# A spectral mixer on eight cores: ScalarE's sum of the next image's magnitudes moved ahead of two of its copies

### Which function is being tuned?

```python
xs = jnp.fft.rfft2(xf32, axes=(1, 2)).reshape(B, H, Wm, NUM_HEADS, BLOCK)   # x is (4, 128, 128, 768)
o1r = relu(einsum('bxyhi,hio->bxyho', xr, w1[0]) - einsum('bxyhi,hio->bxyho', xi, w1[1]) + b1[0])
o1i = relu(einsum('bxyhi,hio->bxyho', xi, w1[0]) + einsum('bxyhi,hio->bxyho', xr, w1[1]) + b1[1])
o2r = einsum('bxyho,hoi->bxyhi', o1r, w2[0]) - einsum('bxyho,hoi->bxyhi', o1i, w2[1]) + b2[0]
o2i = einsum('bxyho,hoi->bxyhi', o1i, w2[0]) + einsum('bxyho,hoi->bxyhi', o1r, w2[1]) + b2[1]
out_c = softshrink(o2r, 0.01) + 1j * softshrink(o2i, 0.01)
out = jnp.fft.irfft2(out_c.reshape(B, H, Wm, C), s=(H, W), axes=(1, 2)) + x
```

### What was edited?

In each slot that has one, `sum_x` is issued right behind `shrink_above`, ahead of `copy_b`, `split_z` and `relu`, where it was the last of the slot. Nothing is added or taken away, and every wait stays with its instruction.

```diff
                 for k in range(-1, NCH):
                     if k >= 1:
                         shrink_above(n, k - 1)
+                    for q in sums_at(k):
+                        if n + 1 < IMAGES:
+                            sum_x(n + 1, q)
                     if k + 3 < NCH:
                         copy_b(n, k + 3)
                     if k == -1 and n == 0:
@@
                     if k + 3 >= NCH and k < LAST:
                         split_z(n, k - 1)
-                    for q in sums_at(k):
-                        if n + 1 < IMAGES:
-                            sum_x(n + 1, q)
                 more = n + 1 < IMAGES
```

### What does the profiler show before the change?

The page is one execution under the profiler, slowest core; times in us unless marked ns, Lnnn a source line. Parts: engine busy times, 40 slices in busy tenths (PEclk is TensorE's granted clock), DMA queues, the critical chain, the costliest instruction groups (busy, mean ns, idle before and its releaser), DMA issues.

```text
span 605.6 us, 16280 instructions; the slowest of 8 cores (599.5 to 605.6 us)
## 1 busy us (share of the span) xinstructions
PE 559.7 (92%) x6270; PEld 482.0 (80%) x6270; DVE 514.7 (85%) x1011; ACT 444.3 (73%) x832; POOL 377.7 (62%) x488
## 2 busy tenths in 40 slices
PE   5979999999998899989999699998999889999795
PEld 4967888779997677769999488777999767887694
DVE  1666898899996698989999589998999869998897
ACT  4655888877776688887878388888777647777684
POOL 4018777714569777750557967771356987784297
PEclk9999999999998999999999999999999989999899
DMA  8944444202774444530677444442377411111055
GB/s 234 267 129 107 129 135 138 70 12 99 235 239 137 139 137 140 155 108 10 214 232 238 122 137 141 142 139 69 123 225 245 151 35 36 37 34 28 36 193 192
DMA packets 53433, 81.58 MB, mean 135 GB/s; under 512 B 11142, under 2 KB 25580, under 8 KB 53356
## 3 DMA queue, kind: packets, MB, share of 16 engines
q1 hardware_dynamic: 53200, 80.46, 43.4%
q10 hardware_dynamic: 156, 0.07, 0.1%
HBM read 45.08 MB, written 25.17 MB: 116 GB/s over the span
## 4 chain that ended last, share of the span: by engine, by line
PE 58%; DVE 13%; ACT 11%; POOL 7%; issue 4%; DMA 4%; SPq 2%; POOLq 0%; ACTq 0%
PE banks L541 13%; PE banks L644 10%; PE banks L607 7%; PE banks L600 4%; PE banks L569 4%; DVE banks L1066 4%; PE banks L661 3%; ACT above L810 3%; PE banks L663 3%; PE banks L662 3%; DMA rest<-imag_rest 3%; PE banks L675 2%; PE banks L677 2%; PE banks L676 2%; POOL imag_rest L486 2%
## 5 line engine op out<-in xcount | busy, mean ns | idle before, releaser
L495 POOL TENSOR_TENSOR ring<-ring,above 128x252 f32<-128x252 f32 x72 | 48.4, 673 | 105.7 <-DVE ring L1106 105.5
L486 POOL TENSOR_TENSOR imag_rest<-xs,high 96x512 f16<-96x512 f32 (+2 forms) x68 | 75.7, 1113 | 41.8 <-ACT high L785 33.1
L479 POOL CAST high<-xs 96x1024 f16<-96x1024 f32 x60 | 62.0, 1033 | 55.7 <-DVE xs L1042 55.3
L1066 DVE SCALAR_TENSOR_TENSOR banks<-banks,scaled,above 128x768 f32<-128x768 f32 (+1 forms) x60 | 60.7, 1012 | 26.1 <-ACT above L810 22.5
L661 PE MATMUL banks<-gh_high,zt 128*128 128x128 f16 x384 | 70.1, 221 | 6.3 <-DVE zt L1089 6.3
L489 POOL TENSOR_TENSOR rest<-xs,high 96x512 f16<-96x512 f32 (+2 forms) x68 | 75.7, 1113 | 0.0
L541 PE MATMUL banks<-fx_scaled,xt 128*128 128x128 f32 x576 | 75.0, 276 | 0.0
L810 ACT ACTIVATE above<-banks,scaled 128x768 f32<-128x768 f32 (+1 forms) x60 | 53.1, 885 | 24.2 <-PE banks L644 24.0
L663 PE MATMUL banks<-gh_low,zt 128*128 128x128 f16 x384 | 70.1, 221 | 0.0
L662 PE MATMUL banks<-gh_rest,zt 128*128 128x128 f16 x384 | 70.0, 221 | 0.0
L541 PEld LDWEIGHTS banks<-fx_scaled,xt 128*128 128x128 f32 x576 | 69.3, 192 | 0.6
(11 more groups left out here) (187 smaller groups left out, 1995.3 us busy)
## 6 DMA issues: line engine op xcount, KB each, us to landing
xt<-x SPq DMA_DIRECT2D x47, 512.0 KB, 4.2
ring<-x SPq DMA_DIRECT2D x72, 256.0 KB, 3.4
out<-ring SPq DMA_DIRECT2D x72, 256.0 KB, 2.5
out<-xt SPq DMA_DIRECT2D x24, 256.0 KB, 2.1
high<-imag_rest SPq DMA_DIRECT2D x120, 32.0 KB, 1.9
t_high<-t_high SPq DMA_DIRECT2D x116, 32.0 KB, 2.7
rest<-imag_rest SPq DMA_DIRECT2D x60, 32.0 KB, 1.9
xt<-x SPq DMA_DIRECT2D x2, 256.0 KB, 4.5
```

Of the source, the lines that this page charges most:

```text
L479: nc.gpsimd.tensor_copy(high[k % 2][0:C, :, 0:m * P], xs[k % 2][:, :, 0:m, :].rearrange("c r k m -> c r (k m)")).then_inc(x_high, 1)
L486: nc.gpsimd.tensor_tensor(imag_rest[k % 2][:, 0:m * P], imag, high[k % 2][0:C, 1, 0:m * P], ALU.subtract).then_inc(imag_ready, 1)
L1066: nc.vector.scalar_tensor_tensor(d, d, lam[n % 2], above[:, 0:m, :], ALU.add, ALU.min).then_inc(z_ready, 1)
```

### What were the times without the change?

| | before |
|---|---|
| median of 3 runs | 607.36 us |
| profiled execution: time / span | 607.44 us / 605.6 us |
| spans of the eight cores | 599.5 to 605.6 us |
| busy: TensorE / VectorE / ScalarE / GpSimd | 92% / 85% / 73% / 62% |
| one sum on ScalarE (L755): activation, then reading the accumulator | 1050 ns + 192 ns, x48 each |
| one slot, from one full `shrink_above` to the next, image 0 | 5.26 us |
| the same, images 1 and 2 (most slots with a sum) | 5.02 us |
| the same, image 3 (no sums) | 4.85 us |

### What did the forecast say?

ScalarE was taken to bound images 1 and 2 at 5.02 us a slot, TensorE image 0. A 2.5 us gain over 24 slots, less 1.2 us at the pipeline's end, nets 1.3 us: 606.0 us, between 603.4 and 608.3.

### Did it help?

New time over old: 1.0070, so slower.

Across eight executions the changed kernel has a median of 611.96 us (610.29 to 614.08), against 608.23 us for the kernel before (eight as well). The ratio is 1.0070, with a 95% interval of 1.0046 to 1.0095: slower by 0.7%, about 4.3 us. The forecast was 606.0 us and at most 608.3. In some executions the cores of one die or of both ran at a lower granted clock and took longer; ratios and means leave these out (of the kernel before one at 659.91 us, without which its median is 607.62 us).

What follows compares the result with a forecast made beforehand.

Steps and rivals of the forecast that it cites:

- Image 0 unchanged: Slots of image 0: at 5.26 us each the chain of waits is TensorE alone, so no effect was expected.
- ScalarE sets the pace in images 1 and 2, and the moved sum fills its waits: Slots of images 1 and 2: 5.02 us on ScalarE; the sum, about 1.04 us, fills waits, leaving ScalarE about 4.6 us.
- The slot will take 4.9 us, because VectorE's work comes 0.6 us later: Slots of images 1 and 2: VectorE's later combine and rest of t1 hold the slot at 4.9 us, against TensorE's 4.85.
- Twelve such slots give 1.2 us an image: Images 1 and 2: a gain of 0.1 us in each of 24 slots, 2.5 us in all.
- The end of the pipeline pays 0.6 us an image: Last chunk's combine, in the last slot with a sum: the 0.6 us delay paid in full in two images, 1.2 us.
- The way to the other side: VectorE can't take up the later combine; slots stay at 5.02 us or grow by 0.05, kernel 609.5 us; slower, chance 0.01.

### Why was the prediction wrong?

The main cause of the measured loss: the last of an image's twelve moved sums sits in the slot that holds the copy of the last of the 17 chunks. It delays a chain (copy, VectorE's combine, GpSimd's split, packing by DMA) at whose end TensorE waits, and in images 1 and 2 nothing hides that. The price shows in the tail of an image, the stretch from its 14th to its 16th upper shrink, where the pipeline of chunks runs out. With that sum alone moved, the kernel was slower by 0.44% (0.20 to 0.68); with it alone put back, the loss fell from 0.70% to 0.30% and the tails of images 1 and 2 from 10.27 and 8.50 us to 8.87 and 7.87 us, against 9.04 and 7.78 in the kernel before. The second part is that the gain expected from the other sums didn't come.

In what follows a slot is one step of that pipeline, from one of ScalarE's upper shrinks to the next; t1 and t2 are the results of the first of the two matmul layers, and a DMA puts a second copy of t2 in place for the second layer (the repeat of t2).

**Image 0 unchanged.** Right: TensorE set its 5.26 us slots before and after, and twelve slots took 63.2 and 63.4 us.

**ScalarE sets the pace in images 1 and 2, and the moved sum fills its waits.** Right. The upper shrink came every 5.02 us with no idle time ahead of it. After the change ScalarE waited 0.44 to 0.64 us for TensorE there.

**The slot will take 4.9 us, because VectorE's work comes 0.6 us later.** The order of events was right: the combine began 2.47 us behind the upper shrink (forecast 2.4), and VectorE's rest of t1, which releases TensorE's next chunk, ended at 6.14 us (forecast 6.1). Slots in which TensorE waited for no transfer took 4.95 us on the mean, so 0.07 us a slot was to be had and not 0.1.

**Twelve such slots give 1.2 us an image.** Wrong, the first of the two steps that failed, and the larger: 2.5 us of gain were forecast in images 1 and 2, and the slots lost 0.7. Twelve slots took 61.61 us in image 1 (60.85 before) and 60.00 in image 2 (60.08 before). The sum counted every slot as free of waits for transfers. TensorE also waited between the two layers, by 2.23 us in twelve slots of image 1 before and 2.38 us after, which the prediction put at nothing. It waited there for the repeat of t2, a DMA of 32 KB that SyncE issues soon behind a 512 KB load of the next image. That is shown by issuing these loads further ahead of it: the repeats then landed in 2.0 us for 3.2 and the waits fell to 0.05 us. What a wait costs depends on who sets the pace. With the sums at their old place, taking these waits away shortened the slots by 0.40 us, since ScalarE with its 5.02 us was late anyway; with the sums moved, it shortened them by 1.8 us. The change turned hidden waits into paid ones. With the loads further ahead in both kernels, the moved sums did win 0.64 and 0.72 us in the slots of images 1 and 2, half of what was forecast.

**The end of the pipeline pays 0.6 us an image.** The mechanism was right and the size was wrong, the second step that failed: the sum had no term for TensorE's clock. The last chunk's combine did come 0.55 us later, but the tails grew by 1.23 and 0.72 us. In image 2, where the granted clock stayed at 1.00, that is near the forecast delay. In image 1 five cores of eight, instead of one, went on at half clock behind the wait. Their tails took 10.6 to 11.0 us and those of the other three 9.0 to 9.5 us, so on such a core it adds some 1.5 us. Of the 1.23 us, an estimate from these tails gives the four additional cores at half clock 0.8 us and the delay itself, seen on the cores at full clock, 0.4 us. The Trainium skill, "TensorE: Matmul & The Clock Gate", Part 1, describes a clock gate with two levels that is set by how busy the array has been of late. The trace agrees: on the slowest core the clock was 1.00 in the stretch with the wait, 0.61 in the one behind it.

**The way to the other side.** The prediction named the right sign of the risk and the wrong mechanism: VectorE was to be too busy to take up the later combine. VectorE took it up: in one slot of image 1 it still sat idle for 0.25 us ahead of the combine. The price put on that way, 609.5 us, lay outside the stated range, which ended at 608.3, so the range left out the case that the prediction itself called the strongest against it.

**Still open.** With eleven sums moved and the twelfth not, the kernel was slower by 0.30% (0.06 to 0.54), about 1.8 us, while its profile shows 0.46, 0.37 and 0.11 us in the slots of images 0, 1 and 2 and the rest spread over stretches that differ between executions. Where that part lies isn't settled. In the profiles of before and after, tails and slots account for 2.8 us on the mean of the cores; the measured 4.3 us is of the slowest core, and another 1.6 us of the profiles stands in a stretch that the change doesn't touch. Nor is it shown why the clock fell on some cores and not on others: on the five, TensorE waited 1.6 to 2.0 us ahead of the packed rest, on two of the other three 1.8 and 2.0 us (on the third 1.0 us, elsewhere in the tail), and in the kernel before one core waited 1.9 us and kept its clock.

### What carries over to other kernels?

When work moves ahead of something in a software pipeline, cost the last slot by itself: the slack that hides a delay in the steady slots ends there, and here a wait of under 2 us was followed, on five cores of eight in one image, by matmuls at half clock. Before counting a gain from relieving the engine that sets the pace, list the waits that hide behind it: here taking the same waits away won 0.4 us while that engine was late and 1.8 us once it wasn't. Look at the order in which a queue issues as well: here a small transfer's time to landing hung on how shortly behind a large one it was issued.

### What did the hardware show that was not expected?

- Half clock behind a wait of 1.6 to 2.0 us: the end of one image's pipeline took 10.6 to 11.0 us on the cores whose granted clock fell and 9.0 to 9.5 us on the others. On one of them a matmul of 512 columns went from 0.39 to 0.63 us within one group of five.
- A transfer of 32 KB landed in 3.2 us when its queue had issued a 512 KB load less than 1.3 us ahead, and in 2.0 us with that load at least 2.5 us ahead. In image 3, with no loads, it took 1.9 us. The Trainium skill, "DMA: Bandwidth & Descriptors", section "Queues, rings and completion order", says that each DMA engine takes the descriptors of a ring in order, and that one issuing engine's transfers share a row of such rings. The landing times agree with it.
- Exchanging these two issues on SyncE (the loads ahead of the packs), and nothing else, made the kernel before faster by 0.66% (0.40 to 0.92), about as much as the change studied here cost.
